# First attention on x loaded with its axes exchanged: centred query weight, rows of 1/std by way of DRAM

## What was changed

x comes in a second time, exchanged on the host (`x_T`, features on partitions), one batch at a time into four buffers. The mean of a row is taken out through the weight: the column means of Wq are subtracted from Wq once. GpSimd computes variances and 1/std from VectorE's statistics, a transfer writes 1/std to DRAM, another brings it back as a row on all 128 partitions, and GpSimd multiplies the exchanged x by it. The tasks "turn" and their copies are gone. The order of the loads is another, the statistics are taken in groups of two batches and two tiles a half, and the keys' context is loaded in two parts.

```diff
...
@@ -521,13 +521,13 @@
...
-GROUPS_X = ((0,), (1, 2), (3, 4, 5), (6, 7, 8, 9, 10), (11, 12, 13, 14, 15))
-X_LOAD = tuple(b if b < 4 else 2 + b // 2 for b in range(B))
-X_LOADS = X_LOAD[-1] + 1
+GROUPS_X = ((0,), (1,)) + tuple((b, b + 1) for b in range(2, B, 2))
...
-STATS_AT = {0: (3, 4), 1: (5,), 3: (6,), 4: (7,), 5: (8,), 6: (9,), 7: (10,), 8: (11,), 9: (12,), 10: (13,), 11: (14,), 12: (15,)}
-VARIANCES_AT = {1: 2, 7: 3, 12: 4}
-ROOTS_AT = {2: 2, 8: 3, 13: 4}
+STATS_AT = {0: tuple(range(2 * TPB, 4 * TPB)), 1: tuple(range(4 * TPB, 5 * TPB)), 2: tuple(range(5 * TPB, 6 * TPB))}
+STATS_AT.update({h: (2 * h + 18, 2 * h + 19) for h in range(3, 2 * B - 9)})
+VARIANCES_AT = {0: 2, 2: 3, **{4 * n - 10: n for n in range(4, len(GROUPS_X))}}
+ROOTS_AT = {h + 1: n for h, n in VARIANCES_AT.items()}
+XT = 4
...
-    yield from (("keys", 0, 0), ("keys", 1, 0), ("values", 0), ("values", 1), ("turn", 0, 0), ("turn", 0, 1), ("query", 0, 0))
+    yield from (("keys", 0, 0), ("keys", 1, 0), ("values", 0), ("values", 1), ("query", 0, 0))
     for n in range(B + 2):
         if n < B:
             yield "query", n, 1
-        if n + 1 < B:
-            yield "turn", n + 1, 0
-            yield "turn", n + 1, 1
...
     probs = region(2, 4, S)
-    normed = region(2, TPB, D)
-    h_t = region(2, KC, S)
+    x_t = region(XT, KC, S)
+    rstd_rows = region(2, S)
+    mean_ones = region(P)
     heads_t = region(2, KC, S)
...
@@ -673,30 +673,65 @@
...
                 def load_x(b):
-                    sp.dma_start(g.res[:, TPB * b:TPB * (b + 1), :], io["x"][b].rearrange("(t p) d -> p t d", p=P)).then_inc(x_loaded[X_LOAD[b]], 16)
-
+                    sp.dma_start(g.res[:, TPB * b:TPB * (b + 1), :], io["x"][b].rearrange("(t p) d -> p t d", p=P)).then_inc(x_loaded[GROUP_OF[b]], 16)
+
+                def load_x_t(b):
+                    sp.dma_start(x_t[:, b % XT], io["x_T"][b].rearrange("(k p) s -> p k s", p=P)).then_inc(x_t_loaded[b % XT], 16)
+
+                def write_rows(group):
+                    sp.wait_ge(s["terms"], group + 1)
+                    sp.dma_start(io["rstd_spill"].rearrange("(u p) -> p u", p=P)[:, tiles_of(group)], g.rstd[:, tiles_of(group)],
+                                 allow_slow_non_contiguous=True).then_inc(s["rows_written"], 16)
+                    sp.wait_ge(s["rows_written"], 16 * (group + 1))
+
+                def load_rows(b):
+                    row = io["rstd_spill"].rearrange("(b a s) -> b a s", b=B, a=1)[b]
+                    sp.dma_start(rstd_rows[:, b % 2], row.to_broadcast([P, S])).then_inc(rows_loaded[b % 2], 16)
+
+                load_x(0)
+                load_x(1)
...
-                sp.dma_start(ctx_t[:, :, :], io["ctx_T"].rearrange("(k p) n -> p k n", p=P)).then_inc(loaded["keys"], 16)
-                load_x(0)
+                context = io["ctx_T"].rearrange("(k p) n -> p k n", p=P)
+                sp.dma_start(ctx_t[:, :, 0:S], context[:, :, 0:S]).then_inc(loaded["keys"], 16)
+                load_x_t(0)
+                sp.dma_start(wq[:, :, :], io["L0_xattn_Wq"].rearrange("(k p) n -> p k n", p=P)).then_inc(loaded["query"], 16)
+                sp.dma_start(g.query_bias[:, :], io["L0_xattn_bq"].rearrange("(k p) -> p k", p=P), allow_slow_non_contiguous=True).then_inc(loaded["query"], 16)
+                write_rows(0)
+                load_rows(0)
+                load_mask(0)
                 sp.dma_start(wv[:, :, :], io["L0_xattn_Wv"].rearrange("(k p) n -> p k n", p=P)).then_inc(loaded["wv"], 16)
+                load_x_t(1)
+                write_rows(1)
+                load_rows(1)
+                load_x(2)
+                load_x(3)
...
-                sp.dma_start(wq[:, :, :], io["L0_xattn_Wq"].rearrange("(k p) n -> p k n", p=P)).then_inc(loaded["query"], 16)
-                sp.dma_start(g.query_bias[:, :], io["L0_xattn_bq"].rearrange("(k p) -> p k", p=P), allow_slow_non_contiguous=True).then_inc(loaded["query"], 16)
-                load_mask(0)
-                load_x(1)
-                load_x(2)
...
-                load_x(3)
+                load_x_t(2)
+                sp.dma_start(ctx_t[:, :, S:], context[:, :, S:]).then_inc(loaded["context"], 16)
+                load_x(4)
+                load_x(5)
+                write_rows(2)
+                sp.wait_ge(s["scaled"], 2)
+                load_rows(2)
                 load_mask(2)
-                for b in range(4, B):
+                load_x_t(3)
+                for b in range(6, B):
...
                 for b in range(3, B):
                     sp.wait_ge(s["masked"], 4 * (b - 2))
+                    if b + 1 < B:
+                        wait_task(sp, "query", b - 3, 1)
+                        load_x_t(b + 1)
+                    if b == GROUPS_X[GROUP_OF[b]][0]:
+                        write_rows(GROUP_OF[b])
+                    sp.wait_ge(s["scaled"], 2 * (b - 1))
+                    load_rows(b)
...
             @block.gpsimd
             def _(pool):
+                nc.gpsimd.memset(mean_ones, 1.0 / D).then_inc(s["means"], 1)
...
-                def norm(b, tiles):
-                    if b >= 2:
-                        wait_task(pool, "turn", b - 2, 1)
-                    pool.wait_ge(s["terms"], GROUP_OF[b] + 1)
-                    for t in tiles:
-                        u = TPB * b + t
-                        nc.gpsimd.tensor_scalar(normed[:, b % 2, t, :], g.res[:, u, :], g.rstd[:, u:u + 1], g.shift[:, u:u + 1],
-                                                ALU.mult, ALU.add).then_inc(s["normed"], 1)
+                    nc.gpsimd.memset(g.ones_blocks[KEYS * e:KEYS * (e + 1), HD * e:HD * (e + 1)], 1.0).then_inc(s["zeroed"], 1)
+                    pool.wait_ge(s["zeroed"], e + 4)
+
+                def scale(b, k):
+                    pool.wait_ge(x_t_loaded[b % XT], 16 * (b // XT + 1))
+                    pool.wait_ge(rows_loaded[b % 2], 16 * (b // 2 + 1))
+                    nc.gpsimd.tensor_tensor(x_t[:, b % XT, k], x_t[:, b % XT, k], rstd_rows[:, b % 2], ALU.mult).then_inc(s["scaled"], 1)
...
-                norm(0, range(TPB))
-                norm(1, range(TPB))
+                def variance(group):
+                    at = tiles_of(group)
+                    pool.wait_ge(s["stats"], group + 1)
+                    chain(nc.gpsimd.tensor_tensor(g.shift[:, at], g.stats[:, at, 1], g.stats[:, at, 4], ALU.subtract))
+                    chain(nc.gpsimd.tensor_tensor(g.shift[:, at], g.shift[:, at], g.shift[:, at], ALU.mult))
+                    chain(nc.gpsimd.tensor_scalar(g.shift[:, at], g.shift[:, at], 0.25, EPS, ALU.mult, ALU.add))
+                    chain(nc.gpsimd.tensor_tensor(g.var[:, at], g.stats[:, at, 2], g.stats[:, at, 5], ALU.add))
+                    chain(nc.gpsimd.tensor_scalar(g.var[:, at], g.var[:, at], 1.0 / D, None, ALU.mult))
+                    nc.gpsimd.tensor_tensor(g.var[:, at], g.var[:, at], g.shift[:, at], ALU.add).then_inc(s["var"], 1)
...
+                def terms(group):
+                    at = tiles_of(group)
+                    pool.wait_ge(s["std"], group + 1)
+                    chain(nc.gpsimd.tensor_tensor(g.shift[:, at], g.rstd[:, at], g.rstd[:, at], ALU.mult))
+                    chain(nc.gpsimd.tensor_tensor(g.shift[:, at], g.shift[:, at], g.var[:, at], ALU.mult))
+                    chain(nc.gpsimd.tensor_scalar(g.shift[:, at], g.shift[:, at], -0.5, 1.5, ALU.mult, ALU.add))
+                    nc.gpsimd.tensor_tensor(g.rstd[:, at], g.rstd[:, at], g.shift[:, at], ALU.mult).then_inc(s["terms"], 1)
+
+                chain = Chain(pool, s["steps"])
+                for group in range(2):
+                    variance(group)
+                    terms(group)
+                for b in range(2):
+                    for k in range(KC):
+                        scale(b, k)
                 for n in range(B + 2):
                     for half in range(2):
+                        h = 2 * n + half
+                        if h in ROOTS_AT:
+                            terms(ROOTS_AT[h])
+                        if h and (h + 3) // 2 < B:
+                            scale((h + 3) // 2, (h + 3) % 2)
                         if n >= 2:
                             residual(n - 2, half)
-                        if n + 2 < B:
-                            norm(n + 2, (0, 1) if half == 0 else (2, 3))
+                        if h in VARIANCES_AT:
+                            variance(VARIANCES_AT[h])
 
...
-                def turn(n, k):
-                    b = bank()
-                    pe.wait_ge(s["normed"], TPB * (n + 1))
-                    for t in range(TPB):
-                        last = nc.tensor.transpose(ps[:, b, P * t:P * (t + 1)], normed[:, n % 2, t, P * k:P * (k + 1)], g.ident32[:, :])
-                    last.then_inc(s["task"], 1)
+                def centre():
+                    pe.wait_ge(loaded["query"], 32)
+                    pe.wait_ge(s["means"], 1)
+                    for k in range(KC):
```

(141 more changed lines are left out.)

## The computation

```python
def _layernorm(x, axis=-1, eps=1e-05):
    m = jnp.mean(x, axis=axis, keepdims=True)
    v = jnp.var(x, axis=axis, keepdims=True)
    return (x - m) / jnp.sqrt(v + eps)

def _L0_xattn_ref(decoder_input, encoder_output, mask, Wq, bq, Wk, bk, Wv, bv, Wo, bo):
    q = _split_heads(decoder_input @ Wq + bq)
    k = _split_heads(encoder_output @ Wk + bk)
    v = _split_heads(encoder_output @ Wv + bv)
    score = jnp.einsum('bhqd,bhkd->bhqk', q, k) / jnp.sqrt(jnp.float32(K))
    score = score * mask
    score = jnp.where(score == 0, jnp.float32(-1000000000.0), score)
    align = jax.nn.softmax(score, axis=-1)
    ctx = jnp.einsum('bhqk,bhkd->bhqd', align, v)
    ctx = ctx.transpose(0, 2, 1, 3).reshape(decoder_input.shape[0], -1, D)
    return ctx @ Wo + bo
...
    # x is 16 x 512 x 256, ctx_1024 is 16 x 64 x 256, 16 heads of 16
    x = x + _L0_xattn_ref(_layernorm(x, axis=-1), ctx_1024, mask_Bx1xSxS2_fk0, ...)
    x = x + _L0_ffn_ref(_layernorm(x, axis=-1), ...)
    x = x + _L1_xattn_ref(ctx_1024, ctx_1024, _layernorm(x, axis=-1), mask_Bx1xSxS2_ik1, ...)
    x = x + _L1_ffn_ref(_layernorm(x, axis=-1), ...)
```

## Baseline

| | |
|---|---|
| median of 3 runs | 880.01 us (879.68 to 881.33) |
| the profiled execution, slowest core | 879.59 us, span 877.8 us |
| TensorE matmul busy, share of the span | 653.0 us, 74% |
| VectorE | 668.2 us, 76% |
| ScalarE | 504.2 us, 57% |
| GpSimd | 205.4 us, 23% |
| GpSimd's normalizations in this stage (64 of 128x256) | 50.3 us, mean 795 ns |
| memory read and written | 28.47 MB and 14.68 MB |

### One profiled run, no edit

How to read it: one execution, slowest core, us unless ns; L and a number is a source line. 1 busy time by engine, 2 the same in 40 slices (tenths; PEclk the granted TensorE clock), 3 DMA queues, 4 the chain that set the end, 5 groups by cost and what they waited for, 6 DMA issues and landing times. The chain is left out here.

```text
span 877.8 us, 10998 instructions; the slowest of 8 cores (870.2 to 877.8 us)
## 1 busy us (share of the span) xinstructions
PE 653.0 (74%) x3736; PEld 341.2 (39%) x3736; DVE 668.2 (76%) x1125; ACT 504.2 (57%) x713; POOL 205.4 (23%) x205
## 2 busy tenths in 40 slices
PE   3689999999999942766666652993628935999996
PEld 1334344434444421322232222532516822566563
DVE  1597899877778848999999995576547564788886
ACT  2366776667667632868899984583146443443441
POOL 2313233232332137999300002000010100000000
PEclk9799999999999975999999996897858956999999
DMA  6920030100103215212100000001000003111101
GB/s 179 294 85 25 1 97 13 49 13 16 33 25 120 73 29 175 97 60 84 48 1 1 0 1 24 1 1 52 19 24 1 2 2 100 45 55 55 55 1 48
DMA packets 31503, 43.92 MB, mean 50 GB/s; under 512 B 4433, under 2 KB 25298, under 8 KB 31186
## 3 DMA queue, kind: packets, MB, share of 16 engines
q1 hardware_dynamic: 31250, 42.64, 15.9%
q0 software_dynamic: 192, 0.52, 0.2%
HBM read 28.47 MB, written 14.68 MB: 49 GB/s over the span
## 5 line engine op out<-in xcount | busy, mean ns | idle before, releaser
L1583 PE MATMUL psum<-w_gu,ffn_in_h 128*128 128x512 f16 x384 | 97.9, 395 | 61.3 <-ACT ffn_in_h L1669 44.2
L1679 ACT ACTIVATE ffn_x<-psum 128x1536 f16<-128x1536 f32 x64 | 94.5, 1476 | 25.3 <-DVE ffn_in_fold L1816 22.1
L2304 PE MATMUL psum<-res,moe_w 128*128 128x512 f16 x408 | 96.0, 387 | 16.7 <-DVE moe_w L2354 16.7
L1040 DVE SCALAR_TENSOR_TENSOR wide<-wide 128x1024 f32<-128x1024 f32 x64 | 78.8, 1232 | 2.2
L737 POOL TENSOR_TENSOR res<-res,front_y 128x512 f32<-128x512 f32 x32 | 41.1, 1284 | 168.3 <-ACT front_y L930 168.3
L1583 PEld LDWEIGHTS psum<-w_gu,ffn_in_h 128*128 128x128 f16 x384 | 33.8, 101 | 117.5 <-ACT ffn_in_h L1669 51.8
L1503 POOL TENSOR_SCALAR res<-res,rstd,shift 128x256 f32<-128x256 f32 x64 | 76.4, 1208 | 0.0
L1037 DVE SCALAR_TENSOR_TENSOR wide<-psum,wide 128x1024 f32<-128x1024 f32 x44 | 53.6, 1218 | 18.7 <-issue 16.2
L784 PE MATMUL psum<-wide,front_wq 128*128 128x512 f32 x128 | 66.5, 643 | 1.3 <-ACT wide L917 0.8
L944 ACT ACTIVATE wide<-wide 128x1024 f32<-128x1024 f32 x64 | 64.5, 1056 | 0.4
L2304 PEld LDWEIGHTS psum<-res,moe_w 128*128 128x128 f16 x408 | 40.5, 100 | 60.1 <-DVE moe_w L2354 16.8
(11 more groups left out here) (305 smaller groups left out, 1220.5 us busy)
## 6 DMA issues: line engine op xcount, KB each, us to landing
res<-x SPq DMA_DIRECT2D x16, 512.0 KB, 10.1
h_spill<-res SPq DMA_DIRECT2D x32, 256.0 KB, 2.4
moe_raw<-expert_cols SPq DMA_DIRECT2D x17, 384.0 KB, 3.3
wide<-mask0T SPq DMA_DIRECT2D x22, 128.0 KB, 3.9
front_mask_rows<-mask SPq DMA_DIRECT2D x4, 512.0 KB, 4.8
k_spill<-keys SPq DMA_DIRECT2D x1, 2048.0 KB, 7.3
v_spill<-values SPq DMA_DIRECT2D x1, 2048.0 KB, 12.2
front_mask<-mask0T SPq DMA_DIRECT2D x10, 128.0 KB, 2.6
```

Of the source, the lines that this page charges most:

```text
L1040: nc.vector.scalar_tensor_tensor(t, t, 0.0, t, ALU.is_equal, ALU.subtract).then_inc(s["filled"], 1)
L1583: last = nc.tensor.matmul(g.psum[:, 3 * j + b, :], h16[:, n % 2, k, j, :], w_gu[:, 0, k, S * b:S * (b + 1)], start=(k == 0), stop=(k == KC ...
L1679: nc.scalar.activation(x[:, n % 2, j, GATE:UP + 1, :].rearrange("p m n -> p (m n)"), banks, ACT.Abs, scale=1.0 / WS)
L2304: last = nc.tensor.matmul(g.psum[:, 2 * (u % 2) + q, :], w[:, x % WBUF, a, at:at + INTER], h_t[:, b, k, c * S:(c + 1) * S], start=(k == 0 ...
```

## Measured

Slower: a run takes 11.9% more time than it did.

The kernel became slower by 105 us: 984.76 us (983.32 to 986.28) against 879.85 us, a ratio of 1.1189 with a 95% interval of 1.1167 to 1.1211. The profiled execution took 984.14 us with a span of 982.4 us. The forecast was 855 us.

A forecast was written before the change was run, and what follows sets the result against it. TensorE was taken to bound the stage until 323 us, VectorE close behind. Transpositions 22 us plus start 4 us, less 1 us for ScalarE's waits for variances, made 25 us saved: 855 us, range 845 to 869 us.

The forecast's parts named there:

- the removed transpositions are worth 22 us of steady work: Steady batches: TensorE without transpositions and their ScalarE copies saves about 1.5 us a batch, VectorE limiting too; 22 us in all.
- GpSimd has room for the scaling and the variances: On GpSimd, 32 products of about 1.3 us replace 64 normalizations of 50.3 us; small variance operations move there from VectorE.
- the start gains 4 us: At the start, x loads first, statistics begin at about 9 us; first query product at about 25 us, not 28.84 us.
- some 6 us: At the start, 1/std going out to DRAM and back was to add some 6 us.
- a slower kernel would come from the round trip being late in each batch: Each batch: late 1/std makes GpSimd's scaling hold query products 2 us more than transpositions did; 885 us; slower given 0.05.

## Afterwards

### Why the prediction was wrong

**Main cause.** The kernel lost 105 us because each write of 1/std to DRAM, 4 KB in 1024 pieces of 4 bytes, took 21.4 us to land (median on the slowest core), and the rows, the scaling and the loads behind it waited for it. With the pieces made 32 bytes wide, 128 a write and only the order of the values changed by it, the write landed in 2.7 us and the kernel took 877 us in place of 984.76 us: 108 us. With the round trip left out altogether, nothing written and the rows loaded at once from other data, it took 849.61 us.

**That the removed transpositions are worth 22 us of steady work:** right, and a little small. From the second group of scores to the end of the stage the kernel before took 41.89 to 323.6 us, 17.6 us a batch; without the round trip it took 36.38 to 292.0 us, 16.0 us a batch. That is 26 us, 1.6 us a batch where 1.5 us was forecast, and it ended much as forecast: from 140 to 180 us TensorE was busy for 39.64 and VectorE for 39.66 of 40 us, though from 220 to 260 us, at 39.82 and 35.37 us, TensorE alone was the limit.

**That GpSimd has room for the scaling and the variances:** right. Without the round trip none of the waits listed for TensorE was for the scaling, and its 32 products took 40.3 us in the changed kernel.

**That the start gains 4 us, with "some 6 us" for 1/std to DRAM and back:** this is the step that failed. The term for the round trip was mis-sized by the price of the write, and in the steady part the sum had the round trip at nothing. The statistics did begin at 9.71 us in place of 16.41 us, but the first round trip took 21 us (14.6 us for the write, 6.4 us for the rows), and the second write, issued at 31.91 us, took another 19.8 us, behind which Wo and the biases waited. The second group of scores came at 69.20 us in place of 41.89 us. Without the round trip it came at 36.38 us, 5.5 us earlier than before, so the round trip took 33 us. The first query product, forecast for 25 us, began at 39.71 us, and without the round trip at 25.67 us behind TensorE's own products. So the early statistics brought some 3 to 5 us when nothing was written. With the wide pieces, whose first round trip took about 10 us, it began at 28.57 us, hardly earlier than the 28.84 us of before.

**That a slower kernel would come from the round trip being late in each batch, at 2 us a batch, 885 us, with a chance of 0.05:** the right mechanism at a third of its price. In the changed kernel the stage took 357.7 us from the second scores on, against 255.6 us without the round trip: 102 us, 6.4 us a batch. In one steady pair of batches 1/std was 21.9 us on its way out and 6.6 us on its way in, 28.5 us. By the order of issue there are about one and a half batches between the write and the query product that needs it, an estimate of 24 us at 16 us a batch. With pieces of 8 bytes that distance was 24.2 us in one pair (200.56 to 224.79 us), and TensorE didn't wait. GpSimd's fixed order then put the residual sum, VectorE and a PSUM bank behind the late rows: with the residual sum put ahead of the scaling, the kernel took 954.62 us, 30 us less.

The sum of the parts: -30.5 us for all that the change does without the round trip, measured as 849.61 against 880.09 us; +27 us for the round trip with 32-byte pieces, 877 against 849.61 us, of which 12 us stand before the second group of scores (48.71 against 36.38 us) and most of the rest before 100 us, where TensorE waited 8.4 us for the scaling and the granted clock was 0.80 from 60 to 100 us in place of 1.00; +108 us for its 4-byte pieces. That makes +105 us.

**What the profile had shown beforehand.** No row of the kernel before had a write of 4-byte pieces. The estimate of 6 us for the two ways came from no row, and the diff had the warning in it: the write's view of DRAM puts neighbouring floats of a partition 128 floats apart, and asks for the non-contiguous form by name. The nearest rows of the kernel before were its three loads of single floats into partitions, 256 of them each: they took 3.2, 8.8 and 9.2 us for 1 KB. Four times as many pieces as the quickest of them, by its 3.2 us, would have been an estimate of 13 us for the write alone, and by the slowest of them 37 us; the write measured lies between. The Trainium skill, in "DMA: Bandwidth & Descriptors", section "Rules for kernel authors", says that a strided last dimension "lowers to one descriptor per element. Rearrange so the last dim is contiguous instead". The trace agrees: 8864 more packets under 512 bytes than before, for 8192 floats. The same page, under "Latency and other measured facts", puts the fixed cost of a transfer at about 2 us; by that page a write with few pieces would have landed in 2 us, an estimate, and the one with 32-byte pieces landed in 2.7 us.

### What to carry to other kernels

Price a small transfer by its pieces before its bytes, as here 4 KB in 1024 pieces took 21.4 us and 256 KB took 6.5 us: count the contiguous runs of its destination, and look for a row of the same form before giving it a number. A round trip through DRAM that stands in a loop must fit into the slack that the order of issue leaves, here 24 us, with its write, its wait and its load together; give the rival in which it doesn't the chance that an unmeasured price deserves. When a late transfer shows up as an odd releaser on TensorE, follow the idle times back over the engines: an operation placed behind the waiting one in a fixed order can be where the stall is passed on, and swapping the two gave back 30 of 105 us.

### What the runs showed of the hardware

- Writes to DRAM from 128 partitions took 21.4, 8.8 and 2.7 us for 4 KB in 1024, 512 and 128 pieces (medians of seven on the slowest core of each run). By the issuing engine's waits the order holds on all cores, but the sizes differ: 512 pieces of 8 bytes had medians of 5.1 to 10.4 us on the eight cores.
- Most of that time lies behind the last recorded piece. Of a write of 1024 pieces issued at 205.89 us, with nothing large ahead of it, all 1040 packets lie before 208 us; it landed at 226.9 us, and from 209 us on the DMA engines' share was 0.00 to 0.05. What it waits for in that time no run here shows. One write of 1024 pieces took only 12.8 us, at 79 us, with no other transfer under way just before it; an empty queue isn't the reason, as the other one shows, and it stays open.
- Loads of 256 KB issued behind such a write in the same queue landed after 20.1 and 22.1 us, in place of 7.0 and 8.2 us, the second with 1.4 MB of other loads ahead of it. The 512 KB loads of the exchanged x, seven of the sixteen issued just ahead of a write, took a median of 10.1 us beside 4-byte pieces and 4.6 us beside 32-byte ones.
- The pauses also cost clock: the granted clock averaged 0.86 over the changed kernel against 0.91 before, and the 256 projection matmuls took 73.3 us in place of 63.8 us.
